# A feed-forward, recurrence, feed-forward kernel: row tiles shared by GpSimd and ScalarE at the last turn, a chunked last group, single roots, and a new order for the first groups

## What was changed

- Last turn: `by_both` also covers the first two groups of pass 3, so ScalarE normalizes two of their four tiles; their `shift` is VectorE's (`shift_last`). The moments of pass 3's first four groups go from GpSimd to ScalarE (`last_moments`). VectorE's `scales` of pass 3 stand later in the loop, and `low_part(groups)` earlier.
- First turn: `rms_step` of pass 1's last group stands one step earlier, ahead of `rnn_scales`.
- The end: the last group's second half goes by chunks of 512 columns, its gram by chunks in another PSUM tile, its output in another too; the diagonals of the last four groups are summed by VectorE as a maximum (the off-diagonal starts at a large negative constant); the second last group's output is scaled by ScalarE and added by GpSimd; the last group is stored in two halves from two queues.
- Single roots: `links` is gone, each group has its own root.
- The start: X of group 1 is loaded ahead of the weights, the total of the first weight is taken ahead of its transposes, and VectorE's limits, reciprocals and statistics of the first groups and TensorE's `turn(1)` stand in another order.

```diff
         def by_both(n):
-            return groups + 2 <= n < 2 * groups
+            return groups + 2 <= n < 2 * groups + 2
+        def diagonal_by_max(F):
+            return F >= 2 * groups - 4
...
@ sync
                 sp.dma_start(X[:, cols(g), :], ...)
-                if g == 0:
+                if g == 1:
                     sp.dma_start(up_raw[:], ...)
-                if g == 1:
                     sp.dma_start(down_raw[:], w_down)
...
@ gpsimd
+            def ln_roots(l, g):
+                if l == 0 or g >= BY_ACT:                      # BY_ACT = 4
+                    ln_moments(l, g)
+                pool.wait_ge(var_set[l], 2 * (g if l == 0 else g + 1))
+                eng.tensor_tensor(root[l][:, g % 2], mv[l][:, cols(g), 1:3], half[:], ALU.pow)
+                ...
...
                     inject_step(r)
+                if s == groups:
+                    rms_step(groups - 1)
                 if 0 <= s - 12 < groups:
                     rnn_scales(s - 12)
-                if k == 0:
-                    ln_roots(3, *links(0)[3])
-                if k + 4 < groups and k % 2 == 1:
-                    ln_roots(link_of(0, k + 3), *links(0)[link_of(0, k + 3)])
+                if k + 3 < groups:
+                    ln_roots(0, k + 3)
...
+            pool.wait_ge(scaled_done, 1)
+            eng.tensor_tensor(X[:, cols(groups - 2), :], X[:, cols(groups - 2), :], scaled, ALU.add)
@ scalar
+            def last_moments(g):
+                act.wait_ge(mv_done[2], g + 1)
+                eng.activation(mv[2][:, cols(g), 2], mv[2][:, cols(g), 1], ACT.Copy, bias=..., scale=...)
+                eng.mul(neg_mean[2][:, cols(g)], mv[2][:, cols(g), 0], -1.0)
...
+                else:                                          # F == LAST
+                    for c in range(2):
+                        gelu_chunk(c)
+                        h_high_chunk(c)
-                if F not in (0, groups):
+                if F not in (0, groups) and not diagonal_by_max(F - 1):
                     sum_squares(F - 1)
...
+                elif r - 11 < BY_ACT:
+                    last_moments(r - 11)
...
-            sum_squares(2 * groups - 1)
+            scale_rows(LAST - 1)
+            act.wait_ge(last_added, 2)
+            eng.dma_start(x_dst[:, tiles - 2:tiles, :], X[:, tiles - 2:tiles, :])
@ tensor
             up(0, 0)
+            turn(1)
+            pe.wait_ge(limit_done, 2)
             up(0, 1)
-            turn(1)
@ vector
+            def sum_squares(F):
+                vec.tensor_reduce(ssq[:, F % 2, :], gram_of(F)[:, :, 0:HALF], AXIS.X, ALU.max)
...
             weight_limits(0)
-            weight_limits(1)
             first_norm()
             ternary_below(0)
             ternary(0)
+            scales(0, 1)
             low_part(0)
-            scales(1, *links(0)[1])
+            stats(0, 2)
+            mean_var(0, 2)
+            weight_limits(1)
             ternary_below(1)
             ternary(1)
             halve_down()
...
+                if r == groups - 1:
+                    low_part(groups)
                 if 0 <= r - 1 < groups:
                     scan(r - 1)
...
-                if 29 <= s <= 2 * groups:
-                    scales(s - 29, *links(2)[s - 29])
-                if r == groups - 1:
-                    low_part(groups)
...
+                    h_low(F, 0)
+                    if s == 2 * groups:
+                        scales(2, s - 29)
+                    if F < LAST:
+                        h_low(F, 1)
+                    else:
+                        h_low_chunk(0)
+                        sum_squares(F - 1)
+                        h_low_chunk(1)
+                        sum_squares(F)
                     finish_ffn(k, q)
                 later_stats(s)
                 if 0 <= r - 1 < groups:
                     add_rnn(r - 1)
+                if 29 <= s < 2 * groups:
+                    scales(2, s - 29)
+                if 29 <= s < 31:
+                    shift_last(s - 29)
```

More of the change, by code:

```diff
@@ L20 @@
 POOL_TILES = 2
+BY_ACT = 4
 HALF = P // 2
@@ L49, in build_macaron @@
         ones = sb("ones", [P, P])
-        half = sb("half", [P, 4 * TILES])
+        half = sb("half", [P, TILES, 2])
         minus_half = sb("minus_half", [P, TILES])
@@ L66, in build_macaron @@
         neg_mean = [sb(f"neg_mean{l}", [P, tiles]) for l in range(3)]
-        shift = sb("shift", [P, tiles])
+        shift = [None, sb("shift1", [P, tiles]), sb("shift2", [P, 2 * TILES])]
         rstd = [sb(f"rstd{l}", [P, tiles]) for l in range(3)]
         var_eps = sb("var_eps", [P, 2, TILES])
-        root = [sb(f"root{l}", [P, 2, 2 * TILES, 2]) for l in range(3)]
-        den = [sb(f"den{l}", [P, 2, 2 * TILES]) for l in range(3)]
+        root = [sb(f"root{l}", [P, 2, TILES, 2]) for l in range(3)]
+        den = [sb(f"den{l}", [P, 2, TILES]) for l in range(3)]
         xn = sb("xn", [P, 2, TILES, d])
@@ L100, in build_macaron, with gram_of, down_of @@
         O = G
+        LAST = 2 * groups - 1
+        scaled = cand[:, 0, :].rearrange("p (t d) -> p t d", d=d)
+        def gram_of(F):
+            return T[:].rearrange("p (t e) -> p t e", e=P) if F == LAST else G
+        def down_of(F):
+            return U01[:, 0, :].rearrange("p (t d) -> p t d", d=d) if F == LAST else Y[:, F % 2]
         total = [G[:, 0, 0:1], U23[:, 1, 0:1]]
@@ L159, in _ @@
                         sp.dma_start(gate_raw[:, n, :], w).then_inc(w_gate_loaded, 16)
-            for g in range(groups):
+            for g in range(groups - 2):
                 sp.wait_ge(ffn_added, groups + g + 1)
                 sp.dma_start(x_dst[:, cols(g), :], X[:, cols(g), :]).then_inc(x_stored, 16)
-            sp.wait_ge(x_stored, 16 * groups)
+            sp.wait_ge(last_added, 1)
+            sp.dma_start(x_dst[:, tiles - 4:tiles - 2, :], X[:, tiles - 4:tiles - 2, :]).then_inc(x_stored, 16)
+            sp.wait_ge(pool_added, 1)
+            sp.dma_start(x_dst[:, cols(groups - 2), :], X[:, cols(groups - 2), :]).then_inc(x_stored, 16)
+            sp.wait_ge(x_stored, 16 * (groups + 1))
         @block.gpsimd
@@ L185, in gram_constants, with ln_moments @@
                     pool.wait_ge(mask_done, n + 1)
[L187 to L191, removed]
+            def ln_moments(l, g):
+                pool.wait_ge(mv_done[l], g + 1)
+                eng.tensor_scalar(mv[l][:, cols(g), 2], mv[l][:, cols(g), 1], RMS_EPS ** 2, LN_EPS * RMS_EPS ** 2,
                                   ALU.mult, ALU.add).then_inc(var_set[l], 1)
-                eng.tensor_scalar(neg_mean[l][:, cols(first, w)], mv[l][:, cols(first, w), 0], -1.0, 1.0,
+                eng.tensor_scalar(neg_mean[l][:, cols(g)], mv[l][:, cols(g), 0], -1.0, 1.0,
                                   ALU.mult, ALU.mult).then_inc(var_set[l], 1)
[L195 to L199, removed]
+            def ln_roots(l, g):
+                if l == 0 or g >= BY_ACT:
+                    ln_moments(l, g)
+                pool.wait_ge(var_set[l], 2 * (g if l == 0 else g + 1))
+                eng.tensor_tensor(root[l][:, g % 2], mv[l][:, cols(g), 1:3], half[:], ALU.pow).then_inc(root_done[l], 1)
+                pool.wait_ge(root_done[l], g + 1)
+                eng.tensor_tensor(den[l][:, g % 2], root[l][:, g % 2, :, 0], root[l][:, g % 2, :, 1],
                                   ALU.add).then_inc(den_done[l], 1)
@@ L203, in first_roots @@
                 pool.wait_ge(var_first, 1)
-                eng.tensor_tensor(root[0][:, 0, 0:TILES, :], mv[0][:, cols(0), 1:3], half[:, 0:2 * TILES].rearrange("p (t e) -> p t e", e=2),
-                                  ALU.pow).then_inc(root_done[0], 1)
+                eng.tensor_tensor(root[0][:, 0], mv[0][:, cols(0), 1:3], half[:], ALU.pow).then_inc(root_done[0], 1)
             def rnn_scales(g):
@@ L228, in rms_step @@
                 pool.wait_ge(ssq_done, F + 1)
-                eng.tensor_tensor(rms[:, par, :], ssq[:, par, :], half[:, 0:TILES], ALU.pow).then_inc(rms_ready, 1)
+                eng.tensor_tensor(rms[:, par, :], ssq[:, par, :], half[:, :, 0], ALU.pow).then_inc(rms_ready, 1)
                 pool.wait_ge(rms_ready, F + 1)
@@ L243, in _ @@
             first_roots()
-            ln_roots(1, *links(0)[1])
+            ln_roots(0, 1)
             norm(1)
-            ln_roots(2, *links(0)[2])
+            ln_roots(0, 2)
             for s in range(0, 3 * groups):
                 k, r, q = s, s - groups, s - 2 * groups
-                if 0 <= k - 2 < groups:
+                if 0 <= k - 2 < groups - 1:
                     rms_step(k - 2)
@@ L290, in rnn_moments @@
                 eng.mul(neg_mean[1][:, cols(g)], mv[1][:, cols(g), 0], -1.0).then_inc(var_set[1], 1)
+            def last_moments(g):
+                act.wait_ge(mv_done[2], g + 1)
+                eng.activation(mv[2][:, cols(g), 2], mv[2][:, cols(g), 1], ACT.Copy, bias=LN_EPS * RMS_EPS ** 2,
+                               scale=RMS_EPS ** 2).then_inc(var_set[2], 1)
```

(130 more changed lines are left out.)

35 lines of the change are left out of this document (18 added, 17 removed).

## The program it belongs to

```python
# x: (32, 256, 128) f32; w_up (512, 128), w_down (128, 512); Wf, Wi, Wh (128, 128)
x = x + 0.5 * ffn(layernorm(x))      # pass 1
x = x + recurrence(layernorm(x))     # pass 2
x = x + 0.5 * ffn(layernorm(x))      # pass 3

def ternary_linear(x, w):            # w_t = sign(w) where |w| > 0.5 * mean|w|, else 0
    rms = sqrt(sum(x * x, -1)) / sqrt(d)
    return (x / (rms + 1e-8)) @ w_t.T
ffn(x) = ternary_linear(gelu(ternary_linear(x, w_up)), w_down)
# recurrence: h_t = f_t * h_(t-1) + i_t * g(x_t Wh), h_0 = 0.5; f, i = sigmoid of x Wf, x Wi;
# g(z) = z + 0.5 for z >= 0, sigmoid(z) below
```

## The kernel as it stood

| | before |
|---|---|
| median of 3 runs (lowest to highest) | 269.42 us (269.13 to 271.91) |
| the profiled execution | 268.21 us, span 266.5 us |
| granted TensorE clock, mean | 0.992 |
| busy: TensorE / VectorE / ScalarE / GpSimd | 239.2 / 233.9 / 221.2 / 213.4 us |
| share of the span | 90% / 88% / 83% / 80% |

### One profiled run, no edit

How to read it: one execution, slowest core, us unless ns; L and a number is a source line. 1 busy time by engine, 2 the same in 40 slices (tenths; PEclk the granted TensorE clock), 3 DMA queues, 4 the chain that set the end, 5 groups by cost and what they waited for, 6 DMA issues and landing times.

```text
span 266.5 us, 9741 instructions
## 1 busy us (share of the span) xinstructions
PE 239.2 (90%) x3759; PEld 167.6 (63%) x3759; DVE 233.9 (88%) x745; ACT 221.2 (83%) x548; POOL 213.4 (80%) x387
## 2 busy tenths in 40 slices
PE   2769999999999998989999987669999999999983
PEld 2436677776777776655555543348677776687762
DVE  3897799999999998799999987696999999988773
ACT  3276999999999999779999864868999999999971
POOL 5579797987978877679999999999898989986131
PEclk9997999999999999999999999999999999999999
DMA  6990000000000000000000000000111211112114
GB/s 195 294 249 3 2 5 2 2 2 4 2 5 1 2 4 2 2 2 0 2 1 0 0 1 2 1 4 2 42 39 45 79 45 42 42 47 77 43 42 121
DMA packets 18046, 9.73 MB, mean 37 GB/s; under 512 B 592, under 2 KB 17872, under 8 KB 18000
## 3 DMA queue, kind: packets, MB, share of 16 engines
q1 hardware_dynamic: 18000, 9.11, 12.6%
HBM read 4.92 MB, written 4.19 MB: 34 GB/s over the span
## 4 chain that ended last, share of the span: by engine, by line
PE 49%; DVE 24%; POOL 9%; ACT 7%; issue 7%; DMA 2%; SPq 1%; POOLq 0%; DVEq 0%; ACTq 0%
PE Y L454 16%; PE U L414 9%; PE G L441 9%; PE U L415 8%; DVE hidden L629 5%; PE T L395 4%; DVE st L647 3%; POOL root L196 3%; DVE h_lo L595 3%; ACT h_hi L308 3%; DVE X L611 3%; DVE cand L619 2%; ACT U L302 2%; POOL inject L240 2%; DVE mv L563 2%
## 5 line engine op out<-in xcount | busy, mean ns | idle before, releaser
L595 DVE SCALAR_TENSOR_TENSOR h_lo<-h_hi,U 128x1024 f16<-128x1024 f16 x64 | 77.0, 1215 | 11.0 <-ACT h_hi L308 10.7
L302 ACT ACTIVATE U<-U 128x1024 f32<-128x1024 f32 x64 | 65.6, 1026 | 16.1 <-PE U L415 15.0
L222 POOL TENSOR_SCALAR xn<-X,neg_mean,rstd 128x128 f32<-128x128 f32 x160 | 69.7, 448 | 6.8 <-DVE rstd L570 4.2
L308 ACT ACTIVATE h_hi<-U 128x1024 f16<-128x1024 f32 x64 | 65.7, 1027 | 1.0
L454 PE MATMUL Y<-down_w,h_hi 128*128 128x128 f16 x512 | 60.9, 220 | 0.0
L454 PE MATMUL Y<-down_w_half,h_lo 128*128 128x128 f16 x512 | 60.6, 219 | 0.0
L414 PE MATMUL U<-xt_hi,up_w 128*128 128x512 f16 x128 | 50.1, 391 | 8.8 <-DVE h_lo L595 4.1
L196 POOL TENSOR_TENSOR root<-mv,half 128x8 f32<-128x8 f32 (+1 forms) x25 | 48.7, 1949 | 2.1
L454 PEld LDWEIGHTS Y<-down_w_half,h_lo 128*128 128x128 f16 x512 | 50.1, 98 | 0.0
L454 PEld LDWEIGHTS Y<-down_w,h_hi 128*128 128x128 f16 x512 | 49.3, 98 | 1.3
L415 PE MATMUL U<-xt_lo,up_w 128*128 128x512 f16 x128 | 50.0, 391 | 0.0
(11 more groups left out here) (80 smaller groups left out, 381.0 us busy)
## 6 DMA issues: line engine op xcount, KB each, us to landing
X<-in_L_attn_x SPq DMA_DIRECT2D x16, 256.0 KB, 5.5
out_x<-X SPq DMA_DIRECT2D x16, 256.0 KB, 2.7
up_raw<-in_L_ffn_w_up SPq DMA_DIRECT2D x1, 256.0 KB, 3.2
down_raw<-in_L_ffn_w_down SPq DMA_DIRECT2D x1, 256.0 KB, 4.2
gate_raw<-in_L_attn_Wh SPq DMA_DIRECT2D x1, 64.0 KB, 3.6
gate_raw<-in_L_attn_Wi SPq DMA_DIRECT2D x1, 64.0 KB, 3.4
gate_raw<-in_L_attn_Wf SPq DMA_DIRECT2D x1, 64.0 KB, 3.3
```

The source lines that it names most:

```text
L222: m = eng.tensor_scalar(xn[:, n % 2, t, :], X[:, c, :], neg_mean[l][:, c:c + 1], rstd[l][:, c:c + 1], ALU.add, ALU.mult)
L302: eng.activation(U[part][:], U[part][:], ACT.Gelu, scale=1.0 / XN_SPLIT).then_inc(gelu_done, 1)
L308: eng.mul(h_hi[:, F % 2, 2 * part:2 * part + 2, :], U[part][:], H_SPLIT).then_inc(h_hi_done, 1)
L595: vec.scalar_tensor_tensor(out=h_lo[:, F % 2, 2 * part:2 * part + 2, :], in0=h_hi[:, F % 2, 2 * part:2 * part + 2, :], scalar=-1.0 / H_SPL ...
```

## Timing with the edit

| | before | after |
|---|---|---|
| median (lowest to highest) | 269.36 us (269.13 to 271.91), 4 runs | 262.98 us (262.54 to 263.17), 4 runs |
| the profiled execution, its span | 268.21 us, 266.5 us | 263.03 us, 261.3 us |
| busy: TensorE / VectorE / ScalarE / GpSimd | 239.2 / 233.9 / 221.2 / 213.4 us | 237.8 / 235.0 / 221.4 / 217.3 us |

What follows compares the result with a forecast made beforehand. Several engines pace the kernel at once, about 5.5 us a group with TensorE never idle. Gains of 4.5 + 3.3 + 1.5 + 1 = 10.3 us of 269.4, with 0.5 us taken back, gave 259.6 us, range 256.5 to 263.5 us.

Steps and rivals of the forecast that it cites:

- the end: After the last group's arrival: shorter last low part, earlier gram, diagonal as one reduction and smaller stores, about 3.3 us off.
- the single roots: In the first pass: one root per group costs GpSimd perhaps 0.6 us per group, near its limit; 0.5 us taken back.
- the start: VectorE need not hold its first limits (7.96 us) for the second weight's sum, second group's input sooner: about 1.5 us.
- the first turn: Turn into the recurrence: the root of 0.96 us starts before the recurrence's scales, not behind them: about 1 us.
- the end's chunks: At the end: half of the last low part (1.23 us) goes, about 0.8 us of the gram's 1.03 us done earlier.
- The last turn: Turn into the last pass: GpSimd's step falls from 5.5 to about 4.2 us, for three steps: about 4.5 us off.
- the low half ahead of the root: Turn into the last pass: the low half no longer waits for the last root, counted within the 4.5 us.
- The diagonal as one reduction: At the end: one reduction replaces ScalarE's row of 0.62 us and more, counted within the 3.3 us.
- smaller stores follow: At the very end: smaller stores come after the diagonal, counted as gain within the 3.3 us.

## Review

### Why the time fell, and by less than forecast

The forecast was 259.6 us, with 256.5 to 263.5 as its range. The time was 262.98 us, faster by 6.4 us where 9.8 were forecast. The main cause is GpSimd's lighter load at the turn into the last pass: in the traces that turn gave 3.7 of 5.2 us, and with it alone put back the kernel took 268.2 us. The forecast had named it. Two of its five terms were mis-sized, the end and the single roots. Of the start, the first turn and the end's chunks none was put back by itself; their sizes are read from the two traces.

**The last turn, forecast 4.5 us: 3.7 measured, and the main cause.** The step said that GpSimd's 5.5 us per group paced the turn into the last pass, and that with half the row tiles and the moments on ScalarE it would be about 4.2 us. It became 4.0 us, and the first gram of the last pass, 0.76 us ahead in the recurrence, came out 4.50 us ahead. With the turn alone put back the kernel took 268.2 us, and its trace lost 3.74 us there. With only GpSimd's load put back it took 266.0 us, with only VectorE's order put back 263.3 us. So GpSimd's load is the cause, and the order a help where the load is high. GpSimd's three steps gave about what was forecast, 11.9 us for 15.7 (4.7, 5.5 and 5.5); what is missing is what the low half ahead of the root was to give beside them. By then the turn waits for ScalarE: its last row tile of 0.48 us, the load of its gelu table of 1.28 us, and gelus and high parts of 1.0 us each stand in the changed kernel's chain of waits from 163.8 to 170.5 us. How much of the missing 0.8 us each of them holds no run shows.

**The end, forecast 3.3 us: 0.7 measured. This step failed, in two places.** First, the forecast had the last group's gram three quarters done when its last chunk arrives. But TensorE, in its fixed order, was still at the output of the group before until 253.47 us, and VectorE's last low chunk, begun at 253.26 us and 0.69 us long, was ready at about 253.95 us. The whole gram was still to be done; chunks brought the start of the gram forward by 0.86 us and no more, where half a low part and most of a gram, 1.4 us, had been counted. The diagonal as one reduction gave 0.50 us, a little less than ScalarE's row of 0.62 us that it replaced. Second, "smaller stores follow" was counted as gain and was a loss of 0.66 us: the second last group, added by GpSimd behind its last root, is ready at 257.9 us, like the last group itself, so that 512 KB instead of 256 KB are stored at the very end, around the last sum. The diagonal and the stores, which had 1.9 of the forecast's 3.3 us, thus made a loss of 0.16 us together. With that store left out the kernel took 262.1 us, 0.9 us less, and the half of the last group that ScalarE issues landed in 1.9 us instead of 2.9. By the Trainium skill, page "DMA: Bandwidth & Descriptors", section "Issuing engines are not separate DMA queues", transfers issued by different engines run on the same 16 DMA engines and interleave. This trace agrees: the half issued by ScalarE took 1.0 us longer beside the store issued by SyncE.

**Single roots, forecast as 0.5 us back: 2.2 us. This step failed in size.** The forecast had seen that GpSimd would be near its limit in the first pass. It then had 5.66 us of work in a row per group, without a gap, where TensorE had come by every 5.5 us; from the third gram to the twelfth 0.6 us of the lead went, all of it by the eighth. The larger part, 1.7 us, was lost in the two groups after, where the last single root falls into a step with the recurrence's first scale and its product (1.3 us with gaps): 7.09 us between two roots of squares. With roots for two groups from the seventh group on, the trace kept those two groups at 5.5 us and was 1.4 us ahead up to the last gram; its times, 262.7 us in the median, do not separate it from the changed kernel, so whether pairs make it faster is open. They can't simply be put back: with pairs from the fifth group on the third gram came 4.0 us late (some 0.9 us of it by a lower clock), and the kernel took 264.0 us, for the new start leaves no time for a root of 2.91 us there. Single roots and the quick start belong together.

**The start, forecast 1.5 us: 1.8 measured, but partly by chance.** VectorE's limits no longer wait for the second weight, and the first grams come 1.4 and 1.8 us sooner. Some 0.9 us of that, or a little more, is TensorE's clock: in the trace before four of the first groups' matmuls, from 20.40 us on, run at the lower clock, after gaps, and come every 0.43 us, and in the trace after every 0.22 us. That the clock fell there is not a matter of the old start: in one trace with the new start (the kernel with roots for two groups from the seventh group on) four matmuls from 19.21 us on come every 0.43 us too (mean granted clock 0.94 from 20 to 30 us). In the six traces that have this start and single roots up to there the third gram stands at 31.4 to 32.1 us, so its lead is 1.3 to 2.0 us over the one trace of before. All of the start's lead is lost again in the first pass, as above.

**The first turn, forecast 1 us: 1.2 measured**, as the forecast had it: the root of squares no longer stands behind the recurrence's scale and product.

**The rest.** In the traces the terms make -1.8 + 2.2 - 1.2 - 3.7 - 0.7 = -5.2 us; the medians give 6.4. Executions of the kernel before vary with the clock: of 27 timed beside the experiments, those at a mean granted clock of 0.992 or 0.993 took 268.3 to 268.8 us, those at 0.987 269.0 to 269.8, those at 0.983 268.9 to 271.1. The changed kernel, at 0.989 to 1.0, took 262.5 to 263.2 us whatever the clock. With the last turn put back the times rose by 5.2 us where the trace shows 3.7, so the long wait of TensorE at that turn probably is what the clock makes dearer. Two traces of kernels with GpSimd's lighter load have the lower clock just there (0.66 from 170 to 175 us); in the one whose turn is wholly as changed this turn took 0.25 us more. What it costs at the old turn was not traced, and stays open.

### What to carry to other kernels

Where an in-order engine paces a turn between stages, add up its work per step and give part of it to an engine that has room just there; then move waits for its results behind work that doesn't need them. When a small operation is split to have its first result sooner, count what the engine that does it has in each step to come, above all in the step where the next stage's work begins. Before finer chunks are counted as a gain at the end, look at what the next engine still has in front of it, and at what else is stored at that moment.

### What the runs showed of the hardware

On GpSimd a power of 8 elements per partition took 1.65 us and one of 16 elements 2.91 us, so a pair costs 0.39 us less than two singles. TensorE's clock can fall to the lower of its two levels in the middle of a start: in the trace before it went from a matmul every 0.21 us at 18.3 us to one every 0.43 us at 20.4 us, the engine having waited for its operands 1.94 us ahead of the former, and 0.23 and 0.15 us between the two (mean granted clock 0.85 from 20 to 30 us, 1.00 in the trace after). It can also fall at a turn between stages: in the run without the second last group's store TensorE waited 1.52 us, made three matmuls 0.21 us apart from 169.71 us on, and from 170.13 us on they came every 0.38 to 0.43 us; in the changed kernel's trace the same wait of 1.52 us had no such fall behind it.
